# Attention over four image areas: one group of weighted values in every slot, between its second and third score, in place of two groups behind every second slot

## The chip, the cores and the metric

The kernel runs on one core of a Trainium2 chip. The metric is the device time in microseconds (us) of one execution. A core has a matrix engine (PE, with its weight loads shown apart as PEld), a vector engine (DVE), a scalar engine (ACT), a general engine (POOL) and a queue engine that issues transfers (SP). Each works through its own list of instructions in order and waits for others on semaphores.

## What is computed

```python
xa = x.reshape(b, c, S, ah, S, aw).transpose(0, 2, 4, 3, 5, 1).reshape(b, A, L, c)   # 8 batches, 4 areas, 1024 tokens, 256 channels
qkv = jnp.einsum('balc,adc->bald', xa, W_in) + b_in[None, :, None, :]
...
scores = jnp.einsum('balhd,bamhd->bahlm', q * scale, k)      # 8 heads of 32 channels
attn = jax.nn.softmax(scores, axis=-1)
o = jnp.einsum('bahlm,bamhd->balhd', attn, v).reshape(b, A, L, c)
o = jnp.einsum('balc,adc->bald', o, W_out) + b_out[None, :, None, :]
y = o + xa
...
y = (y - mu) * jax.lax.rsqrt(var + EPS) * gamma + beta       # layer norm over the channels
```

## The kernel before

There are 32 pairs of batch and area. One **turn** treats one pair, and there are turns -1 to 32, of which those from 1 on are written as a loop with two turns in its body. In a turn the scores and the softmax of the current pair are made, while the queries, keys and values of the next pair are projected and the output of the last pair is finished.

A turn has 32 **slots**, eight (one for each block of 128 keys) for each of four **steps** (a group of four heads, and one half of the queries). In slot u PE makes, for each head j of the group, one score tile of 128 keys by 512 queries (`scores`, line 637, into one of two buffers `ps_s`). ACT takes the exponential of each into `probs` (line 474), a ring of four slots. The third score tile of a slot waits for the exponential of the first, the fourth for that of the second, and the first two of the next slot for the third and the fourth: `pe.wait_ge(exp_done, p.at(N_E, c - 1))`.

Beside them PE makes in every slot two chunks of the scores of a step ahead with queries on the partitions (`max_chunk`, line 652, into `ps_m`), and DVE reduces each to its row maximum (`row_neg`, line 593). When all 16 chunks of a step are reduced, a "maxrow" transposes the maxima on PE (line 723), for the correction rows of that step's scores.

The **weighted values** of a slot are one group of four matmuls into `ps_o` (`weighted`, line 664), for four heads side by side, each on 32 columns of the array. POOL adds the exponentials of the slots of a step into `sums` (line 395); at the start of the second slot of the next step a "rowsum" on PE sums them over the keys (lines 677 and 683), DVE turns them and divides (lines 530 to 539), and line 539 empties `ps_o` into `attn`. The first group of the next step waits for that (`o_normed`).

All other work of PE hangs in a table, `FILL`: slot, place (START: ahead of the first score; MID: behind the second; END: behind the slot), kind, number, pair. Every odd slot but 1, 9, 17 and 25 has a piece at MID: a projection of queries or keys ("qk", whose result ACT and then DVE read, lines 417 and 510), of values ("v", line 422), or of the output ("outproj"). Slots 2, 10, 18 and 26 have one as well. Rowsums stand at START of 1, 9, 17, 25, maxrows at START of 5, 13, 21, 29, the mean at END of 6 and the variance at END of 10.

Of the kernel before, what the change touches and what calls it, by code (L numbers as in the profile page):

```python
# [25 lines left out]
GH = HEADS // GROUPS  # L26
STEPS = GROUPS * 2
KEYS = TOKENS // P
SLOTS = STEPS * KEYS
# [27 lines left out]
LAST, CUR, NEXT = "last", "cur", "next"  # L57
# [79 lines left out]
def build(nc, x, w_in, b_qk, b_v, w_out, b_out, gamma, beta, ident_in, out):  # L137
    with ExitStack() as ctx:
# [3 lines left out]
        def sem(name):  # L142
            return ctx.enter_context(nc.semaphore(name))
# [71 lines left out]
        exp_done = sem("exp_done")  # L215
# [398 lines left out]
        def _(pe):  # L614
# [15 lines left out]
            def scores(turn, u, j):  # L630
                p, s, t = turn.pair, u // KEYS, u % KEYS
                if t == 0 and j == 0:
                    pe.wait_ge(crows_loaded, p.at(N_CROWS, 32 * (s + 1)))
                c = GH * u + j
                if c >= 2 or LAST in turn.has:
                    pe.wait_ge(exp_done, p.at(N_E, c - 1))
                pe.matmul(ps_s[:, j % 2, :], k_stack[0:ROWS, s // 2, j, t * P:(t + 1) * P],  # L637
                          q_stack[0:ROWS, s // 2, s % 2, j, :], start=True, stop=True).then_inc(scores_done, 1)
# [18 lines left out]
            def weighted(pair, parity, u):  # L657
                s, t = u // KEYS, u % KEYS
                pe.wait_ge(exp_done, pair.at(N_E, GH * (u + 1)))
                if t == 0 and not (pair.reg is None and pair.off == 0 and s == 0):  # L660
                    pe.wait_ge(o_normed, pair.at(STEPS, s))
                for j in range(GH):
                    h = s // 2 * GH + j
                    ins = pe.matmul(ps_o[DH * j:DH * (j + 1), :], v[:, parity, t, h * DH:(h + 1) * DH],  # L664
                                    probs[:, u % PRING, j * HALF:(j + 1) * HALF],
                                    start=(t == 0), stop=(t == KEYS - 1), tile_position=(0, DH * j))
                ins.then_inc(pv_done, 1)

            def fill(turn, kind, i, whose):
                n = turn.filled(kind, i)  # L670
                pair = turn.whose(whose)
                if not (turn.edge(-1) and n == 0):
                    pe.wait_ge(x_freed, n)
                if kind == "rowsum":
                    for t in range(ADDS + 1, KEYS):
                        for j in range(GH):
                            ins = pe.matmul(ps_x[DH * j:DH * (j + 1), :], ones[:, :],  # L677
                                            probs[:, t % PRING, j * HALF:(j + 1) * HALF],
                                            start=(t == ADDS + 1), stop=False, tile_position=(0, DH * j))
                    ins.then_inc(tail_used, 1)  # L680
                    pe.wait_ge(summed, pair.at(N_SUM, 2 * ADDS * (i + 1)))
                    for j in range(GH):
                        ins = pe.matmul(ps_x[DH * j:DH * (j + 1), :], ones[:, :],  # L683
                                        sums[:, i % 2, j * HALF:(j + 1) * HALF],
                                        start=False, stop=True, tile_position=(0, DH * j))
                elif kind == "outproj":
                    half, m = i // 2, i % 2
                    pe.wait_ge(res_loaded, pair.at(N_RES, N_RES))
                    pe.wait_ge(o_normed, pair.at(STEPS, 3 + half))
                    for t in range(CT):  # L690
                        ins = pe.matmul(ps_x[:, :], wo[:, t, m * P:(m + 1) * P],  # L691
                                        attn[:, t, half * HALF:(half + 1) * HALF], start=(t == 0), stop=(t == CT - 1))
                elif kind in ("mean", "var"):
                    if kind == "var":
                        pe.wait_ge(sq_done, pair.at(CT, CT))
                    for t in range(CT):
                        src = y[:, t, :] if kind == "mean" else (square, stat_all)[t]
                        for j in range(4):
                            ins = pe.matmul(ps_x[DH * j:DH * (j + 1), 0:QUARTER], mean_w[:, :],  # L699
                                            src[:, j * QUARTER:(j + 1) * QUARTER],  # L700
                                            start=(t == 0), stop=(t == CT - 1), tile_position=(0, DH * j))
                elif kind == "qk":
                    g, qk, half = i // 4, i // 2 % 2, i % 2
                    col = qk * CHANNELS + g * P
                    pe.wait_ge(x_lo_made, pair.at(CT, CT))
                    pe.wait_ge(w_ready, pair.at(N_W, N_W))
                    for t in range(CT):
                        for k, (wt, xt) in enumerate(TERMS):
                            ins = pe.matmul(ps_x[:, :], wt[:, t, col:col + P], xt[:, t, half * HALF:(half + 1) * HALF],  # L709
                                            start=(t == 0 and k == 0), stop=(t == CT - 1 and k == len(TERMS) - 1))  # L710
                elif kind == "v":
                    pe.wait_ge(x_lo_made, pair.at(CT, CT))
                    pe.wait_ge(w_ready, pair.at(N_W, N_W))
                    for part in range(2):
                        kt = 2 * i + part
                        for t in range(CT):
                            for k, (wt, xt) in enumerate(TERMS):
                                ins = pe.matmul(ps_x[:, part * CHANNELS:(part + 1) * CHANNELS],  # L718
                                                xt[:, t, kt * P:(kt + 1) * P], wt[:, t, 2 * CHANNELS:3 * CHANNELS],
                                                start=(t == 0 and k == 0), stop=(t == CT - 1 and k == len(TERMS) - 1))  # L720
                elif kind == "maxrow":
                    pe.wait_ge(chunk_maxed, pair.at(N_CHUNK, CHUNKS * (i + 1)))
                    ins = pe.transpose(ps_x[0:CHUNKS, 0:P], row_neg[:, i % 2, :], ident[:, :])  # L723
                ins.then_inc(x_filled, 1)

            def users(turn, u, place):
                for slot, where, kind, i, whose in turn.fill:
                    if (slot, where) == (u, place):
                        fill(turn, kind, i, whose)

            def emit(turn):
                p = turn.pair
                for u in range(SLOTS):
                    users(turn, u, START)
                    for j in range(GH):
                        if CUR in turn.has:
                            scores(turn, u, j)
                        if j % 2 == 0:
                            max_chunk(turn, u, j // 2)
                        if j == 1:  # L740
                            users(turn, u, MID)
                    if u % 2 == 0:
                        for b in (u - 2, u - 1):
                            if u > 0 and CUR in turn.has:
                                weighted(p, turn.parity, b)
                            elif u == 0 and LAST in turn.has:
                                weighted(p.plus(-1), 1 - turn.parity, SLOTS + b)
                    users(turn, u, END)

            turns(pe, emit)  # L750


# [30 lines left out]
```

## Time and profile before

| | |
|---|---|
| median of 3 runs | 4988.26 us (4974.07 to 4990.09) |
| the profiled execution | 4983.18 us, span 4981.3 us |
| PE busy | 4575.7 us (92%), 24224 instructions |
| PEld busy | 2395.1 us (48%) |
| DVE, ACT, POOL busy | 3244.4 (65%), 2890.6 (58%), 3005.3 (60%) |
| mean granted TensorE clock | 0.96 |

An execution and its span differ by 1.9 us, so times can be worked out on the span. Matmuls are pipelined and their ends are modelled: what one costs in a stream is the distance from its start to the start of the next. The granted clock is given as a share of 2.4 GHz.

### The profile page before, as it was taken

The page shows a single profiled execution, that of the slowest core. Times are in us where ns is not written, and L with a number is a line of the kernel's source. Part 1 is how long each engine was busy: PE and PEld are TensorE (multiplying, and loading weights), DVE is VectorE, ACT ScalarE, POOL GpSimd, SP SyncE. Part 2 cuts the span into 40 slices and gives each one's busy share as a digit, 9 for nine tenths or more (in the row PEclk, how much of TensorE's full clock was granted, in tenths as well). Part 3 has the DMA queues.
Part 4 walks back from the last instruction along what each step waited for, and adds up shares of the span by engine and source line. Part 5 has one row for each costly group of instructions (what it writes and reads, how often), then busy time and mean ns, then how long its engine had stood idle before and what let it go on. Part 6 is the DMA issues. An engine that isn't in the chain of part 4 may idle for free.

```text
span 4981.3 us, 79421 instructions
## 1 busy us (share of the span) xinstructions
PE 4575.7 (92%) x24224; PEld 2395.1 (48%) x24224; DVE 3244.4 (65%) x3366; ACT 2890.6 (58%) x4932; POOL 3005.3 (60%) x1287
## 2 busy tenths in 40 slices
PE   6999999999999999999999999999999999999997
PEld 4544454444444444444444444445444444454442
DVE  5666666666666666666666666666666666666673
ACT  2556555565556655555555556656566565565554
POOL 1666566656665666666566656656665566566664
PEclk8999999999999999999999999999999999999998
DMA  4223133232232331332322322313323223233231
GB/s 142 59 70 83 39 81 82 61 86 67 67 82 69 75 77 44 82 81 60 99 53 66 86 70 73 77 44 82 90 65 88 46 71 82 67 79 66 55 73 39
DMA packets 173331, 358.07 MB, mean 72 GB/s; under 512 B 32992, under 2 KB 72032, under 8 KB 172896
## 3 DMA queue, kind: packets, MB, share of 16 engines
q1 hardware_dynamic: 172896, 352.58, 29.3%
q8 instruction: 236, 3.87, 0.3%
q14 instruction: 199, 1.63, 0.1%
HBM read 77.21 MB, written 38.27 MB: 23 GB/s over the span
## 4 chain that ended last, share of the span: by engine, by line
PE 77%; ACT 11%; issue 8%; ACTq 1%; SPq 1%; DVE 1%; POOL 1%; DMA 1%; POOLq 0%
PE ps_s L637 21%; PE ps_o L664 20%; PE ps_m L652 12%; ACT probs L474 9%; PE ps_x L709 7%; PE ps_x L677 4%; PE ps_x L691 4%; PE ps_x L718 4%; PE ps_x L683 2%; PE ps_x L699 1%; ACT L474 1%; POOL sums L395 1%; PE ps_x L723 1%; ACT parts L417 0%; DVE row_neg L593 0%
## 5 line engine op out<-in xcount | busy, mean ns | idle before, releaser
L593 DVE TENSOR_REDUCE row_neg<-ps_m 128x1 f32<-128x1024 f32 x2048 | 2468.4, 1216 | 1101.6 <-PE ps_m L652 1083.4
L474 ACT ACTIVATE probs<-ps_s 128x512 f32<-128x512 f32 x4096 | 2345.3, 597 | 1246.1 <-PE ps_s L637 1150.7
L395 POOL TENSOR_TENSOR sums<-sums,probs 128x1024 f32<-128x1024 f32 x1024 | 2403.3, 2377 | 133.0 <-ACT probs L474 128.0
L637 PE MATMUL ps_s<-q_stack,k_stack 98*128 98x512 f32 x4096 | 1862.8, 457 | 335.7 <-ACT probs L474 247.2
L395 POOL TENSOR_TENSOR sums<-probs 128x1024 f32<-128x1024 f32 x256 | 606.7, 2389 | 1802.4 <-ACT probs L474 1802.4
L637 PEld LDWEIGHTS ps_s<-q_stack,k_stack 98*128 98x128 f32 x4096 | 781.1, 191 | 1247.0 <-ACT probs L474 785.0
L652 PE MATMUL ps_m<-k_stack,q_stack 96*128 96x512 f32 x4096 | 1324.3, 405 | 15.4 <-DVE row_neg L593 15.3
L664 PE MATMUL ps_o<-probs,v 128*32 128x512 f32 x8192 | 1061.7, 639 | 0.0
L652 PEld LDWEIGHTS ps_m<-k_stack,q_stack 96*128 96x128 f32 x4096 | 795.7, 195 | 156.6 <-issue 41.7
L664 PEld LDWEIGHTS ps_o<-probs,v 128*32 128x32 f32 x8192 | 222.4, 113 | 534.6 <-issue 341.5
L417 ACT ACTIVATE parts<-ps_x,bqk 128x512 fp32r<-128x512 f32 x256 | 176.2, 688 | 252.3 <-PE ps_x L709 240.3
L530 DVE STREAM_TRANSPOSE stat_t<-ps_x 128x512 f32<-128x512 f32 x128 | 91.7, 717 | 297.4 <-PE ps_x L683 297.4
L691 PE MATMUL ps_x<-attn,wo 128*128 128x512 f32 x512 | 245.0, 600 | 3.5 <-DVE attn L539 2.7
L677 PE MATMUL ps_x<-probs,ones 128*32 128x512 f32 x2048 | 246.6, 599 | 0.0
L709 PE MATMUL ps_x<-x_hi,w_hi 128*128 128x512 f32 x512 | 208.3, 407 | 4.5 <-DVE parts L510 3.1
L709 PE MATMUL ps_x<-x_lo,w_hi 128*128 128x512 f32 x512 | 203.5, 397 | 0.0
L709 PE MATMUL ps_x<-x_hi,w_lo 128*128 128x512 f32 x512 | 203.2, 397 | 0.0
L510 DVE SCALAR_TENSOR_TENSOR parts<-ps_x,bqk,parts 128x512 fp32r<-128x512 f32 x256 | 189.9, 742 | 19.7 <-ACT parts L417 19.7
L432 ACT ACTIVATE max_hi<-ps_x 16x128 fp32r<-16x128 f32 x128 | 34.2, 267 | 247.7 <-PE ps_x L723 247.7
L560 DVE TENSOR_TENSOR max_lo<-ps_x,max_hi 16x128 fp32r<-16x128 f32 x128 | 35.7, 279 | 199.1 <-ACT max_hi L432 199.1
L718 PE MATMUL ps_x<-w_hi,x_hi 128*128 128x256 f32 x512 | 152.2, 297 | 8.2 <-DVE x_lo L565 4.4
L422 ACT ACTIVATE v<-ps_x 128x512 f32<-128x512 f32 x128 | 76.4, 597 | 135.7 <-PE ps_x L718 135.7
(53 smaller groups left out, 2297.6 us busy)
## 6 DMA issues: line engine op xcount, KB each, us to landing
q_stack<-parts SPq DMA_DIRECT2D x256, 256.0 KB, 4.1
k_stack<-parts SPq DMA_DIRECT2D x256, 256.0 KB, 4.4
scratch<-in_x SPq DMA_DIRECT2D x32, 1024.0 KB, 8.8
q_stack<-parts SPq DMA_DIRECT2D x256, 128.0 KB, 4.4
k_stack<-parts SPq DMA_DIRECT2D x256, 128.0 KB, 3.9
y<-in_x SPq DMA_DIRECT2D x32, 1024.0 KB, 5.1
scratch<-stat_q SPq DMA_DIRECT2D x256, 128.0 KB, 2.7
out_y<-y SPq DMA_DIRECT2D x32, 1024.0 KB, 10.7
```

The costliest lines, as they stand in the source:

```text
L395: pool.tensor_tensor(acc, first, probs[:, u % PRING, cols], ALU.add).then_inc(summed, 1)
L417: act.activation(parts[:, qk, 0, half * HALF:(half + 1) * HALF], ps_x[:, :], ACT.Identity, bias=bqk[:, 2 * g + qk:2 * g + qk + 1]).then_in ...
L474: act.activation(probs[:, u % PRING, j * HALF:(j + 1) * HALF], ps_s[:, j % 2, :], ACT.Exp, scale=SCALE).then_inc(exp_done, 1)
L510: dve.scalar_tensor_tensor(out=lo, in0=ps_x[:, :], scalar=bqk[:, 2 * g + qk:2 * g + qk + 1], in1=hi.bitcast(F32), op0=ALU.add, op1=ALU.sub ...
L593: dve.tensor_reduce(row_neg[:, step % 2, c:c + 1], ps_m[:, c % 2, :], mybir.AxisListType.X, ALU.max, negate=True).then_inc(chunk_maxed, 1)
L637: pe.matmul(ps_s[:, j % 2, :], k_stack[0:ROWS, s // 2, j, t * P:(t + 1) * P], q_stack[0:ROWS, s // 2, s % 2, j, :], start=True, stop=True) ...
L652: ins = pe.matmul(ps_m[:, c % 2, mh * HALF:(mh + 1) * HALF], q_stack[0:QROWS, g, step % 2, j, lt * P:(lt + 1) * P], k_stack[0:QROWS, g, j, ...
L664: ins = pe.matmul(ps_o[DH * j:DH * (j + 1), :], v[:, parity, t, h * DH:(h + 1) * DH], probs[:, u % PRING, j * HALF:(j + 1) * HALF], start= ...
L677: ins = pe.matmul(ps_x[DH * j:DH * (j + 1), :], ones[:, :], probs[:, t % PRING, j * HALF:(j + 1) * HALF], start=(t == ADDS + 1), stop=Fals ...
L691: ins = pe.matmul(ps_x[:, :], wo[:, t, m * P:(m + 1) * P], attn[:, t, half * HALF:(half + 1) * HALF], start=(t == 0), stop=(t == CT - 1))
L709: ins = pe.matmul(ps_x[:, :], wt[:, t, col:col + P], xt[:, t, half * HALF:(half + 1) * HALF], start=(t == 0 and k == 0), stop=(t == CT - 1 ...
L718: ins = pe.matmul(ps_x[:, part * CHANNELS:(part + 1) * CHANNELS], xt[:, t, kt * P:(kt + 1) * P], wt[:, t, 2 * CHANNELS:3 * CHANNELS], star ...
```

## The change

In each slot PE now makes one group of weighted values, that of two slots before, between the second score and the piece at MID. Before, the groups of the two preceding slots stood together behind the fourth score of every even slot. As the last group of a step now comes after the rowsum's slot has begun, the rowsum names its wait for the step's exponentials itself.

```diff
                 if kind == "rowsum":
+                    pe.wait_ge(exp_done, pair.at(N_E, GH * KEYS * (i + 1)))
                     for t in range(ADDS + 1, KEYS):
...
                         if j == 1:
+                            if u >= 2 and CUR in turn.has:
+                                weighted(p, turn.parity, u - 2)
+                            elif u < 2 and LAST in turn.has:
+                                weighted(p.plus(-1), 1 - turn.parity, SLOTS + u - 2)
                             users(turn, u, MID)
-                    if u % 2 == 0:
-                        for b in (u - 2, u - 1):
-                            if u > 0 and CUR in turn.has:
-                                weighted(p, turn.parity, b)
-                            elif u == 0 and LAST in turn.has:
-                                weighted(p.plus(-1), 1 - turn.parity, SLOTS + b)
                     users(turn, u, END)
```

Lists of PE's instructions show it at two places. The first is the end of a slot that stands ahead of a maxrow (slot 4 of a turn). Before, from the second chunk of the slot to the maxrow:

```order
L652 MATMUL ps_m<-k_stack,q_stack 128x512 [waits chunk_maxed]
L652 MATMUL ps_m<-k_stack,q_stack 128x512
L636 REGISTER_ALU
L637 MATMUL ps_s<-q_stack,k_stack 128x512 [waits exp_done]
L664 MATMUL ps_o<-probs,v 32x512 [waits exp_done]
L664 MATMUL ps_o<-probs,v 32x512 x3
L664 MATMUL ps_o<-probs,v 32x512 [waits exp_done]
L664 MATMUL ps_o<-probs,v 32x512 x3
L673 REGISTER_ALU
L722 REGISTER_ALU [waits x_freed]
L723 MATMUL ps_x<-ident,row_neg 16x128 [waits chunk_maxed]
L659 REGISTER_ALU
```

The same place of the changed kernel, from its one group on:

```order
L664 MATMUL ps_o<-probs,v 32x512 [waits exp_done]
L664 MATMUL ps_o<-probs,v 32x512 x3
L636 REGISTER_ALU
L637 MATMUL ps_s<-q_stack,k_stack 128x512 [waits exp_done]
L650 REGISTER_ALU
L652 MATMUL ps_m<-k_stack,q_stack 128x512 [waits chunk_maxed]
L652 MATMUL ps_m<-k_stack,q_stack 128x512
L636 REGISTER_ALU
L637 MATMUL ps_s<-q_stack,k_stack 128x512 [waits exp_done]
L673 REGISTER_ALU
L723 REGISTER_ALU [waits x_freed]
L724 MATMUL ps_x<-ident,row_neg 16x128 [waits chunk_maxed]
```

Between the last chunk and the maxrow that waits for its maximum stood a score and two groups; now there is the score alone.

The second is the middle of an odd slot with a projection (slot 7 of a turn), from its second score to its third. Before:

```order
L637 MATMUL ps_s<-q_stack,k_stack 128x512 [waits exp_done]
L673 REGISTER_ALU
L709 MATMUL ps_x<-x_hi,w_hi 128x512 [waits w_ready,x_lo_made,x_freed]
L709 MATMUL ps_x<-x_lo,w_hi 128x512
L709 MATMUL ps_x<-x_hi,w_lo 128x512
L709 MATMUL ps_x<-x_hi,w_hi 128x512
L709 MATMUL ps_x<-x_lo,w_hi 128x512
L709 MATMUL ps_x<-x_hi,w_lo 128x512
L636 REGISTER_ALU
L637 MATMUL ps_s<-q_stack,k_stack 128x512 [waits exp_done]
```

In the changed kernel:

```order
L637 MATMUL ps_s<-q_stack,k_stack 128x512 [waits exp_done]
L664 MATMUL ps_o<-probs,v 32x512 [waits exp_done]
L664 MATMUL ps_o<-probs,v 32x512 x3
L673 REGISTER_ALU
L710 MATMUL ps_x<-x_hi,w_hi 128x512 [waits w_ready,x_lo_made,x_freed]
L710 MATMUL ps_x<-x_lo,w_hi 128x512
L710 MATMUL ps_x<-x_hi,w_lo 128x512
L710 MATMUL ps_x<-x_hi,w_hi 128x512
L710 MATMUL ps_x<-x_lo,w_hi 128x512
L710 MATMUL ps_x<-x_hi,w_lo 128x512
L636 REGISTER_ALU
L637 MATMUL ps_s<-q_stack,k_stack 128x512 [waits exp_done]
```

The projection has got the group ahead of it; the end of the slot is unchanged. DVE, ACT, POOL and SP have the same lists in both kernels.

## Rows read from the trace of the kernel before

**Rows 1.** The page: the chain that ended last, shares by engine.
```profile
PE 77%; ACT 11%; issue 8%; ACTq 1%; SPq 1%; DVE 1%; POOL 1%; DMA 1%; POOLq 0%
```

**Rows 2.** Timeline of slots 22 and 23: start, length, engine, line, tiles, count, idle before.
```profile
2018.68 0.50 PE L637 MATMUL ps_s<-q_stack,k_stack 98*128 98x512 f32 x1 [0.53 <-ACT probs L474]
...
2020.36 0.64 PE L652 MATMUL ps_m<-k_stack,q_stack 96*128 96x512 f32 x2
2020.83 0.40 PE L637 MATMUL ps_s<-q_stack,k_stack 98*128 98x512 f32 x1
2021.16 1.93 PE L664 MATMUL ps_o<-probs,v 128*32 128x512 f32 x16
2023.02 0.50 PE L637 MATMUL ps_s<-q_stack,k_stack 98*128 98x512 f32 x1
...
2023.83 0.40 PE L637 MATMUL ps_s<-q_stack,k_stack 98*128 98x512 f32 x1
2025.44 0.40 PE L637 MATMUL ps_s<-q_stack,k_stack 98*128 98x512 f32 x1
...
2026.86 0.50 PE L637 MATMUL ps_s<-q_stack,k_stack 98*128 98x512 f32 x1 [0.32 <-ACT probs L474]
```

**Rows 3.** The chain within slot 22: start, length, what.
```profile
2019.37 0.61 ACT probs L474
...
2020.02 0.50 PE ps_s L637
```

**Rows 4.** Timeline: what follows two groups, at slot 19 and at slot 24.
```profile
2006.38 0.19 PEld L637 LDWEIGHTS ps_s<-q_stack,k_stack 98*128 98x128 f32 x1 [0.84 <-issue]
...
2029.34 1.92 PE L664 MATMUL ps_o<-probs,v 128*32 128x512 f32 x16
2031.08 1.90 PE L677 MATMUL ps_x<-probs,ones 128*32 128x512 f32 x16
```

**Rows 5.** Timeline: the end of slot 20, ahead of a maxrow.
```profile
2011.18 2.57 DVE L593 TENSOR_REDUCE row_neg<-ps_m 128x1 f32<-128x1024 f32 x2 [0.21 <-PE ps_m L652]
...
2011.86 0.63 PE L652 MATMUL ps_m<-k_stack,q_stack 96*128 96x512 f32 x2
...
2014.51 0.09 PEld L723 LDWEIGHTS ps_x<-ident,row_neg 128*16 128x16 f32 x1 [0.84 <-DVE row_neg L593]
```

**Rows 6.** Timeline: DVE and the first scores of slots 17 and 18.
```profile
1994.18 2.35 DVE L575 TENSOR_TENSOR y<-y,scratch 128x1024 f32<-128x1024 f32 x2
...
1997.55 0.50 PE L637 MATMUL ps_s<-q_stack,k_stack 98*128 98x512 f32 x1
1997.68 0.72 DVE L530 STREAM_TRANSPOSE stat_t<-ps_x 128x512 f32<-128x512 f32 x1 [1.15 <-PE ps_x L683]
...
2001.06 0.50 PE L637 MATMUL ps_s<-q_stack,k_stack 98*128 98x512 f32 x1 [0.96 <-ACT probs L474]
...
2001.43 0.67 DVE L539 TENSOR_TENSOR attn<-ps_o,inv_sum 128x512 f32<-128x512 f32 x1
```

**Rows 7.** Timeline: first scores of slots 0, 1, 25, 27, and 0 again.
```profile
1911.77 0.50 PE L637 MATMUL ps_s<-q_stack,k_stack 98*128 98x512 f32 x1 [0.32 <-ACT probs L474]
...
1919.40 0.50 PE L637 MATMUL ps_s<-q_stack,k_stack 98*128 98x512 f32 x1
...
2033.77 0.50 PE L637 MATMUL ps_s<-q_stack,k_stack 98*128 98x512 f32 x1
...
2041.62 0.50 PE L637 MATMUL ps_s<-q_stack,k_stack 98*128 98x512 f32 x1
...
2063.61 0.49 PE L637 MATMUL ps_s<-q_stack,k_stack 98*128 98x512 f32 x1 [2.10 <-issue]
```

**Rows 8.** Timeline: the middle of slot 12.
```profile
2125.29 1.28 ACT L474 ACT_TABLE_LOAD   x1
...
2127.23 0.79 PE L637 MATMUL ps_s<-q_stack,k_stack 98*128 98x512 f32 x1 [2.81 <-ACT probs L474]
```

**Rows 9.** The stretch behind it: busy of PE, PEld, DVE, ACT, POOL; PEclk, DMA.
```profile
2127.50:2134.00 6.50, 6.50 (x27) 2.53 (x28) 2.26 (x4) 2.37 (x6) 4.68 (x2) 0.63 0.30 67
```

## The prediction

> **What bounds the kernel now.** I read the page's chain first: three quarters of it are PE and 11% ACT [rows 1]. So PE's own list sets the time, with ACT's exponentials breaking in. Then I read the timeline slot by slot, since a slot is a fixed list and what waits can be seen in the distances between starts.
>
> Slots 22 and 23 are a plain pair: 2018.68, 2023.02, 2026.86, so 4.34 and 3.84 us, 8.18 together [rows 2]. PE stands idle once in each. In the odd slot the next slot's first score waits 0.32 for an exponential (in distances the wait is longer, about 0.46), because the projection has held ACT back. In the even slot the third score comes at 2020.02, right behind the end of the first exponential (2019.37 + 0.61 = 2019.98) [rows 3]; about 0.3 us is lost there. Then come fourth score, both groups, and the next slot's first score finds all exponentials done. The two groups, 2021.16 to 2023.02, are thus not only work: ACT catches up behind them.
>
> A turn takes 2063.61 - 1911.77 = 151.8 us [rows 7]; 31 such turns are nearly the whole kernel (turns 0 and 31 count as one half each beyond the 30 full ones).
>
> **Pieces of a slot** (from start to start). First to second score 0.81 (2023.02 to 2023.83), third to fourth likewise: 0.34 to the chunk, 0.47 for it (2020.36 to 2020.83). Fourth score to group 0.33 (2020.83 to 2021.16) [rows 2]. Two groups 1.74 where fp32 work of the same layout follows (2029.34 to 2031.08) [rows 4], so one is 0.87; 1.86 where a score follows [rows 2], so going back to full-width weights costs about 0.11. That weight load shows the reason: it starts together with its matmul, after 0.84 idle, though it waits for nothing [rows 4]. From a score's start to its exponential 0.69 (2018.68 to 2019.37), the exponential 0.61, release 0.04 [rows 2, 3]: 1.34 from a score to the one two behind it, if ACT is free.
>
> The Trainium skill, TensorEngine Tiling, Key Properties, says that changing the tiling mode drains TensorE. The 0.84 in [rows 4] agrees. TensorE: Matmul & The Clock Gate (step-by-step) says that weight loads are pulled ahead of running matmuls where row groups don't conflict; by that alone the returns would be free and the sum some 100 us lower, and the row speaks against it.
>
> **The changed slots.** The second score stands at 0.81, the group at 0.81 + 0.33 = 1.14, and the third score at 1.14 + 0.87 + 0.11 = 2.12.
>
> *Odd slots with a piece at MID* (12 a turn). The piece starts behind a group: 0.33 + 0.87 + 0.11 = 1.31 in place of the score's own 0.23, +1.08; with a slower first matmul, as behind any return (0.34 for 0.23), +1.18. I take +1.12. The end of the slot keeps its wait, since it is counted from the end of the piece. 12 x 1.12 = +13.4.
>
> *Plain even slots* (14, 22, 30). The first exponential is long done at 2.12: that wait is gone. Fourth score 2.93, free for the next slot at 3.16. But the next slot's first score needs the exponential of the third: 2.12 + 1.34 = 3.46. The wait has moved, not gone. 3.45 for 4.34: 3 x -0.89 = -2.7.
>
> *Even slots ahead of a maxrow* (4, 20, 28). From the second chunk's start to the end of its reduction are 1.89 (2011.86; 2011.18 + 2.57 = 2013.75), and the maxrow came at 2014.51, with 0.76 to spare only because both groups stood before it [rows 5]. Now only a score does. Chunk at 2.12 + 0.34 = 2.46, reduced at 4.35, maxrow 4.40, next slot 4.62: +0.25 each, +0.75. The maxrow wait is about 1.2 us, of which the score would have waited 0.3 anyway. Behind PE in that wait stands the whole next slot.
>
> *Slot 12.* Its third score waits for two table loads of 1.28 on ACT, 2.81 idle [rows 8]. That score's time doesn't move; the group goes into the gap. Behind it, 0.34 + 1.89 + 0.05 + 0.22 = 2.50 to the next slot in place of 0.81 + 0.33 + 1.86 = 3.00: -0.5.
>
> *Even slots ahead of a rowsum or the mean* (8, 16, 24; 6; 0). Slot 24 is 2033.77 - 2026.86 = 6.91 [rows 2, 7]. New: fourth score 2.93, + 0.33, + rowsum and return 2.69 (2031.08 to 2033.77) [rows 4, 7] = 5.95. -0.96 for each of 8, 16, 24 and 6, -3.8. Slot 0 takes 7.63 (1919.40 - 1911.77) [rows 7], since ACT converts inputs in it and delays the fourth score to about 2.8; the group fits in that delay: 7.63 - 5.95, -1.7.
>
> *Slots 1 and 25* have no piece. Slots 25 and 26 take 7.85 [rows 7]; with 26 like slot 18, 5.32 (2001.06 to 2006.38) [rows 4, 6], 2.53 are left for 25. New 3.45: +0.91 each, +1.8. Slots 9 and 17 take 3.51 (1997.55 to 2001.06) [rows 6]; ACT holds them by long activations, which hide a part of the group. Between 0 and +0.9; +0.3 each, +0.6.
>
> *Slots 2, 10, 18, 26* have a piece and had both groups behind it. The piece starts +1.12 later. From third score to the next slot: before 5.32 - 0.81 - 1.61 = 2.90 (1.61 from 2023.83 to 2025.44), now the 1.42 of slot 23 (2025.44 to 2026.86) [rows 2, 4, 6]. Added to the 1.12: -0.36, -1.45 for four. But their group is the first of a step and waits for `attn`. DVE takes 2001.43 + 0.67 - 1997.68 = 4.42 from the first transposition to it, and before that has two 1.2 us operations on y or x in slots 0, 8, 16 (2.35 from 1994.18) [rows 6]. In the changed kernel these follow the reduction that ends at 4.35, so the transposition starts at 6.75 and `attn` is there at 11.2, where the group is wanted at 5.95 + 3.45 + 1.14 = 10.5, later by what slots 9 and 17 wait. Waits of 0.6, 0.5 and 0.1; slot 26 0.45, by its second chunk: in all +1.65. Sum +0.2. Without the wait the four would gain.
>
> **Clock.** After the 2.81 idle the stretch behind was granted 0.63 on average, between the two levels 1.2 and 2.4 GHz [rows 9]; the loop's return shows 2.10 idle [rows 7], about as much as is left of the gap in the new slot 12. That gap (2.81 less a group) is followed by the maxrow's wait; I keep the drop and its price, about (1 - 0.63) x 6.5 = 2.4, and count no new ones.
>
> POOL (60% busy, by the table above) and SP have the same work, and as a step gets longer they have more time for it; if POOL's sums came late, the rowsum would wait for them by as much, four times a turn. The new wait of the rowsum is for exponentials that earlier scores have waited for: nothing.
>
> **Sum.** 13.4 - 2.7 + 0.75 - 0.5 - 3.8 - 1.7 + 1.8 + 0.6 + 0.2 = +8.0 a turn. x 31 = +250; a little less in the first and last turns, which lack pieces: +235 on 4983.2, **5220 us**, 4.7% slower. The execution worked from is 5 us below the median; both lie within the 16 us of the runs, so about 0.3% is what can be told from no change.
>
> **Rivals.**
> 1. *Half of it.* Returns to full width hidden, and the chunk's maximum earlier than I have it: 0.2 less on 16 slots is -3.2, and 1.0 less on three maxrows -3.0; 31 x 1.8 = 56 is left, 5040. If only the clock stays up in slot 12, -2.4 x 31 = -75: 5145. For it: the gap there is filled by a group. Against it: rows 4 and 5 show both costs. The Trainium skill's rule on weight loads, above, is the first half of this. Chance 0.17.
> 2. *More half-clock stretches.* The new waits at maxrows and at the first group of a step put PE idle closer together. One more drop a turn at 2.4: +75, 5295; two, 5370. Against it: each is about 1.2 at most, half of the gap behind which the fall is seen [rows 8, 9]. Chance 0.10.
> 3. *Faster.* The group fills the third score's wait in every even slot, 0.3 plus its slower start 0.1: 0.41 x 16 x 31 = -205, 4780. It decides where the next slot's first score stops waiting, so if the exponential of the third score took under 1.05 us from its score rather than 1.34. [rows 3] speaks against that. 0.07.
> 4. *No change*: gain and loss cancel. 0.03.
>
> My forecast has 0.63, its own range 5150 to 5290. With half of rivals 1 and 2 at its edges the range for 8 in 10 is 5085 to 5300. Slower by over 0.3%: 0.63 + 0.17 + 0.10 = 0.90; same 0.03; faster 0.07.
>
> **What would show it.** Plain pairs at about 8.4 us, with the even slot's first wait gone and a new one on the next first score. PE waiting for row_neg ahead of line 724, about 1.2 us, four times a turn: some 140 us in all, where DVE reductions cost it next to nothing before. Odd slots of 4.95. Waits for `attn` before some first groups. The prediction is wrong if the piece behind a group starts without the return's cost, if the maxrow waits under 0.5 us, or if the number of half-clock stretches moves much.

## The result: 3.9% slower

The changed kernel takes 5178.64 us (median of 4 runs, 5177.34 to 5178.89), the kernel before 4983.18 us in the same series (4974.07 to 4990.09). The ratio is 1.0393, 95% interval 1.0373 to 1.0413. The forecast was 5220, range 5085 to 5300.

The page of the changed kernel's profile: the span, busy times, and the chain that ended last.

```profile
span 5176.9 us, 79549 instructions
...
PE 4705.6 (91%) x24224; PEld 2287.6 (44%) x24224; DVE 3254.3 (63%) x3366; ACT 2896.2 (56%) x4932; POOL 3012.8 (58%) x1287
...
PE 69%; DVE 12%; issue 11%; ACT 6%; SPq 1%; DMA 1%; ACTq 0%; DVEq 0%
```

The engines' instructions are the same in number, and no engine is busier in share. What is new is DVE: it held 1% of the chain before [rows 1], and 12% now. Who waits for it is in the list of waits (engine, line, who was waited for: us in total, times, longest).

```profile
PE ps_s L637 <- ACT probs L474: 210.8, 457, 2.0
...
PE ps_x L724 <- DVE row_neg L593: 135.7, 128, 1.4
...
PE ps_o L664 <- DVE attn L539: 53.0, 126, 0.6
```

The maxrow waits for its last maximum 128 times, four in each of 32 turns, 135.7 us in all. A first group of a step waits for `attn` 126 times, 0.4 us each. Before, neither wait was on PE in any number.

The timeline of the changed kernel, from the end of slot 20 to the end of slot 23, answers to [rows 2] and [rows 5] (start, length, engine, line, operation; idle before it at the end).

```profile
2096.76 0.63 PE L652 MATMUL ps_m<-k_stack,q_stack 96*128 96x512 f32 x2
...
2097.43 1.23 DVE L593 TENSOR_REDUCE row_neg<-ps_m 128x1 f32<-128x1024 f32 x1 [0.91 <-PE ps_m L652]
...
2098.71 0.28 PE L724 MATMUL ps_x<-ident,row_neg 128*16 128x128 f32 x1 [1.08 <-DVE row_neg L593]
2098.80 0.49 PE L637 MATMUL ps_s<-q_stack,k_stack 98*128 98x512 f32 x1
...
2104.05 0.50 PE L637 MATMUL ps_s<-q_stack,k_stack 98*128 98x512 f32 x1 [0.53 <-ACT probs L474]
2104.39 0.62 PE L652 MATMUL ps_m<-k_stack,q_stack 96*128 96x512 f32 x2
2104.85 0.40 PE L637 MATMUL ps_s<-q_stack,k_stack 98*128 98x512 f32 x1
2105.18 1.06 PE L664 MATMUL ps_o<-probs,v 128*32 128x512 f32 x8
2106.18 0.50 PE L637 MATMUL ps_s<-q_stack,k_stack 98*128 98x512 f32 x1
...
2108.17 0.40 PE L637 MATMUL ps_s<-q_stack,k_stack 98*128 98x512 f32 x1
2108.50 1.06 PE L664 MATMUL ps_o<-probs,v 128*32 128x512 f32 x8
...
2109.49 0.19 PEld L710 LDWEIGHTS ps_x<-x_hi,w_hi 128*128 128x128 f32 x1 [0.84 <-issue]
...
2110.99 0.40 PE L637 MATMUL ps_s<-q_stack,k_stack 98*128 98x512 f32 x1
...
2112.42 0.50 PE L637 MATMUL ps_s<-q_stack,k_stack 98*128 98x512 f32 x1 [0.32 <-ACT probs L474]
```

The last chunk of slot 20 begins at 2096.76, its reduction ends at 2098.66, and the maxrow starts at 2098.71 after 1.08 us idle. Slots 22 and 23 take 8.37 us together, for 8.18 before: in slot 22 the group fills the place of the third score's wait, and in slot 23 it is plain addition, with the 0.32 idle at its end as before.

The distances between the first scores of all slots, averaged over the 30 full turns, give the whole account (us a turn, changed kernel less the kernel before):

| slots | forecast | measured |
|---|---|---|
| 12 odd slots with a piece | +13.4 | +15.7 |
| 14, 22, 30 | -2.7 | -3.0 |
| 4, 20, 28 (ahead of a maxrow) | +0.75 | +0.46 |
| 12 | -0.5 | -2.7 |
| 8, 16, 24, 6 | -3.8 | -3.7 |
| 0 | -1.7 | -2.0 |
| 1, 25 | +1.8 | +1.6 |
| 9, 17 | +0.6 | 0.0 |
| 2, 10, 18, 26 | +0.2 | 0.0 |
| a turn | +8.0 | +6.2 |

Times 31 that is 193 us; the spans differ by 195.6. Two of the rows hold more than the group's own price: of the +15.7 of the odd slots 2.0 stand in slot 13 and come from the clock (below), and in slots 0, 18 and 31 the kernel before lost time at half clock or at the loop's return that the changed kernel loses less of.

### The profile page after: what moved, and what is told of

It reads as the page before. It is cut to its first block, busy times and chain, and to the rows that moved or that the text cites. A ratio compares the mean times of both kernels' runs of the same rounds, so it can differ in the third digit from the quotient of the medians.

```text
span 5176.9 us, 79549 instructions
## 1 busy us (share of the span) xinstructions
PE 4705.6 (91%) x24224; PEld 2287.6 (44%) x24224; DVE 3254.3 (63%) x3366; ACT 2896.2 (56%) x4932; POOL 3012.8 (58%) x1287
## 4 chain that ended last, share of the span: by engine, by line
PE 69%; DVE 12%; issue 11%; ACT 6%; SPq 1%; DMA 1%; ACTq 0%; DVEq 0%
PE ps_o L664 18%; PE ps_s L637 16%; PE ps_m L652 13%; PE ps_x L710 8%; PE ps_x L692 5%; ACT probs L474 5%; PE ps_x L719 4%; DVE row_neg L593 4%; PE ps_x L678 2%; DVE attn L539 2%; DVE y L571 1%; DVE y L575 1%; PE ps_x L700 1%; DVE inv_sum L535 1%; DVE stat_t L530 1%
## 5 line engine op out<-in xcount | busy, mean ns | idle before, releaser
L664 PE MATMUL ps_o<-probs,v 128*32 128x512 f32 x8192 | 1118.6, 619 | 53.0 <-DVE attn L539 53.0
L664 PEld LDWEIGHTS ps_o<-probs,v 128*32 128x32 f32 x8192 | 162.9, 109 | 409.4 <-issue 279.0
L710 PE MATMUL ps_x<-x_hi,w_hi 128*128 128x512 f32 x512 | 239.3, 467 | 4.5 <-DVE parts L510 3.1
L710 PEld LDWEIGHTS ps_x<-x_hi,w_hi 128*128 128x128 f32 x512 | 101.5, 198 | 251.9 <-issue 232.7
L692 PEld LDWEIGHTS ps_x<-attn,wo 128*128 128x128 f32 x512 | 86.7, 189 | 171.3 <-issue 156.2
L724 PE MATMUL ps_x<-ident,row_neg 128*16 128x128 f32 x128 | 38.1, 298 | 135.7 <-DVE row_neg L593 135.7
```

What stands on the lines that cost most here:

```text
L692: ins = pe.matmul(ps_x[:, :], wo[:, t, m * P:(m + 1) * P], attn[:, t, half * HALF:(half + 1) * HALF], start=(t == 0), stop=(t == CT - 1))
```

## Experiments

Seven kernels, each timed together with the kernel before, which took 4975.27 us in the first series (the first four) and 4978.17 in the second, on another chip. The changed kernel itself was not timed in these series, so a difference against its 5178.64 us is good to some 10 us (the kernel before moved by 8 between that series and the first). The theory: the loss lies in the place, since a group behind the fourth score covers ACT's exponentials and DVE's last maximum. The rival: it lies in the splitting, which adds returns to full-width work (a return: full-width matmuls behind ones that use 32 or 16 columns). Of these a full turn has 16 in the kernel before, 42 in the changed one, 32 with one group at the end of each slot, and 26 with two groups in the middle of even slots. All edits but those of the kernels without the square root are made to the changed kernel.

**One group a slot, at the end of the slot.**

```diff
-                            if u >= 2 and CUR in turn.has:
-                                weighted(p, turn.parity, u - 2)
...
                             users(turn, u, MID)
...
+                    if u >= 2 and CUR in turn.has:
+                        weighted(p, turn.parity, u - 2)
+                    elif u < 2 and LAST in turn.has:
+                        weighted(p.plus(-1), 1 - turn.parity, SLOTS + u - 2)
                     users(turn, u, END)
```

> One group of weighted values (that of two slots before) in every slot, as in the changed kernel, but behind the fourth score, where the pairs stood before. My theory, that the cost lies in the new place (what a group hides behind the fourth score) and little in the splitting: an odd slot with a projection takes 0.81 + 1.61 + 0.70 + 1.31 = 4.43 us, a plain even one 3.47, a pair 7.90 for 8.18 before; over a turn about -2.3 us, so 4910 us, ratio to the kernel before 0.986. The rival, that one group a slot costs by the returns from 32-column to full-width work, 16 more a turn at 0.2 us or more: +3.2 us a turn, 5080, ratio 1.02.

Measured: 4819.31 us, ratio 0.9677 (0.9649 to 0.9706): faster than both kernels, and by 90 us more than expected. The timeline, first of a plain pair (slots 22, 23), then of slot 12 to the next:

```profile
1957.55 0.50 PE L637 MATMUL ps_s<-q_stack,k_stack 98*128 98x512 f32 x1
...
1961.03 0.50 PE L637 MATMUL ps_s<-q_stack,k_stack 98*128 98x512 f32 x1
...
1961.84 0.39 PE L637 MATMUL ps_s<-q_stack,k_stack 98*128 98x512 f32 x1
...
1963.44 0.40 PE L637 MATMUL ps_s<-q_stack,k_stack 98*128 98x512 f32 x1
...
1965.47 0.50 PE L637 MATMUL ps_s<-q_stack,k_stack 98*128 98x512 f32 x1
...
2059.35 0.50 PE L637 MATMUL ps_s<-q_stack,k_stack 98*128 98x512 f32 x1
...
2062.76 0.50 PE L637 MATMUL ps_s<-q_stack,k_stack 98*128 98x512 f32 x1 [2.20 <-ACT probs L474]
...
2065.13 0.50 PE L637 MATMUL ps_s<-q_stack,k_stack 98*128 98x512 f32 x1
```

3.48 + 4.44 = 7.92, as the theory had it (3.47 + 4.43). First scores start without a wait in both slots: the wait of 0.32 at the end of the odd slot is gone, and the group takes its place. The surplus is mostly in slot 12, which is 2.9 us shorter than before on average over the turns (slot 13 gives 0.5 of it back). Slot 11 now ends with a group under which ACT empties the projection, so ACT reaches its table loads earlier against PE, and PE's gap is 2.20 for 2.81 [rows 8]. The larger part is the clock. In the turn shown, the stretch behind the gap ran at full clock (the columns of [rows 9]), for 0.63 there:

```profile
2063.00:2069.50 6.50, 6.42 (x35) 3.31 (x34) 4.11 (x5) 4.49 (x9) 6.15 (x3) 1.00 0.36 84
```

In the trace's record of the granted clock, a half-clock stretch begins in slot 12 in all 31 turns of the kernel before and in 20 here; slots 12 and 13 have 6.1 us at half clock a turn there and 2.8 here. The maxrows wait for little, but a wait of another kind is longer than before (1.3 us, once):

```profile
PE ps_s L637 <- DMA q_stack<-max_lo: 9.8, 14, 1.8
...
PE ps_x L724 <- DVE row_neg L593: 2.6, 8, 1.4
```

It stands ahead of slot 24, whose scores need the correction rows of the maxrow of slot 21: slot 23 takes 4.44 without it and 4.82 on average. That transfer comes too late at times now that the slots are shorter.

**Both groups in every even slot, between second and third score.**

```diff
                         if j == 1:
+                            if u % 2 == 0:
+                                for b in (u - 2, u - 1):
+                                    if u > 0 and CUR in turn.has:
+                                        weighted(p, turn.parity, b)
+                                    elif u == 0 and LAST in turn.has:
+                                        weighted(p.plus(-1), 1 - turn.parity, SLOTS + b)
                             users(turn, u, MID)
```

> Both groups stay together in every even slot, but stand between its second and third score. It changes the place alone. My theory: plain even slots 4.2 us (for 4.34), slots ahead of a maxrow 5.4 (for 4.37), waits for attn of 0.6 to 1.6 before the first group of a step: +6.5 us a turn, 5185 us, ratio 1.04, nearly all of the changed kernel's loss with none of its splitting. The rival (splitting costs): within 1% of the kernel before.

Measured: 5183.43 us, ratio 1.0419 (1.0392 to 1.0445). The place, without the splitting, costs what the change costs. It is not the place alone, though: ahead of the rowsums, the mean, the variance and the maxrows, the groups no longer share their return with the work behind them, which makes 10 returns more a turn. These are not what it loses by: the slots ahead of a rowsum or the mean (0, 6, 8, 16, 24) are all shorter than before, by 0.06 to 1.0 us, while those ahead of the maxrows of slots 5, 21 and 29 are 1.0 longer each, and the first slots of the steps that wait for `attn` (2, 10, 18, 26) 6.4 together, half-clock stretches behind the waits included. Its waits:

```profile
PE ps_x L724 <- DVE row_neg L593: 139.1, 128, 1.4
...
PE ps_o L664 <- DVE attn L539: 83.5, 102, 1.3
```

The two experiments together decide between theory and rival: splitting without the new place, with 16 returns more than before, gains 3.2%; the new place without splitting, with 10 more, loses 4.2%.

**The piece ahead of the group.**

```diff
                         if j == 1:
+                            users(turn, u, MID)
                             if u >= 2 and CUR in turn.has:
                                 weighted(p, turn.parity, u - 2)
                             elif u < 2 and LAST in turn.has:
                                 weighted(p.plus(-1), 1 - turn.parity, SLOTS + u - 2)
-                            users(turn, u, MID)
```

> The changed kernel with the piece at MID ahead of the group, so that the group stands between the projection and the third score and ScalarE can empty the projection under it. My theory: the next first score comes 0.38 us behind the fourth rather than 0.73 (seven slots with qk by 0.35 to 0.55, v slots by 0.26), and the waits for attn before a step's first group (about 2 us a turn) vanish: -5.9 us a turn against the changed kernel, 4995 us, ratio to the kernel before 1.00. If the loss is in the number of returns to full width, which stays the same, it is like the changed kernel: 1.04.

Measured: 5032.72 us, ratio 1.0111 (1.0081 to 1.0141): 146 us better than the changed kernel, 38 short of what was expected. Slot 26, from the second score on, and ACT's emptying of its projection:

```profile
2057.37 0.40 PE L637 MATMUL ps_s<-q_stack,k_stack 98*128 98x512 f32 x1
2057.61 0.39 PE L710 MATMUL ps_x<-x_hi,w_hi 128*128 128x512 f32 x1
...
2059.07 1.06 PE L664 MATMUL ps_o<-probs,v 128*32 128x512 f32 x8
2060.06 0.50 PE L637 MATMUL ps_s<-q_stack,k_stack 98*128 98x512 f32 x1
...
2060.87 0.89 PE L637 MATMUL ps_s<-q_stack,k_stack 98*128 98x512 f32 x2
```
```profile
2059.18 0.69 ACT L417 ACTIVATE parts<-ps_x,bqk 128x512 fp32r<-128x512 f32 x1 [0.76 <-PE ps_x L710]
```

ACT works from 2059.18 to 2059.87, under the group, and the fourth score and the next slot's first stand in one row: no idle between them. Of the 126 waits of a group for `attn` 3 are left, 1.6 us in all. The waits of the maxrows stay (137.3 us). Most of the missing 38 us is a new wait: the output projection of slot 27 comes too soon behind the piece of slot 26, which DVE hasn't emptied. Slot 27 is 0.9 us longer for it, 28 us in all.

```profile
PE ps_x L692 <- DVE parts L510: 19.9, 31, 0.7
```

**The maxrow behind the second score.**

```diff
-    (5, START, "maxrow", 1, CUR), (5, MID, "outproj", 3, LAST), (6, END, "mean", 0, LAST),
+    (5, SECOND, "maxrow", 1, CUR), (5, MID, "outproj", 3, LAST), (6, END, "mean", 0, LAST),
...
                         if j == 1:
+                            users(turn, u, SECOND)
...
-                    if kind == "maxrow" and (u, place) == (slot, 0):
+                    if kind == "maxrow" and (u, place) == (slot, 1):
```

> The changed kernel with the maxrow behind the second score of its slot, ahead of the group, in place of ahead of the first score; ScalarE and VectorE read it one exponential and one reduction later. My theory: the slots ahead of it fall from 4.5 to 3.3 us, its own slot grows by about 0.25: -0.95 x 4 = -3.8 us a turn, 5060 us, ratio 1.016. If the wait for the maxima hides something else, the time stays at 5179.

Measured: 5036.29 us, ratio 1.0115 (1.0088 to 1.0142), 142 us better than the changed kernel for the 118 expected. Slots 4, 20 and 28 take 3.33 us for 4.5, slots 5, 21 and 29 0.34 more each. The maxrow now shares its return with the group behind it, 4 returns fewer a turn, so a small part of the gain is theirs. What is left of the wait is on the weight load, hidden:

```profile
PEld ps_x L724 <- DVE row_neg L593: 20.2, 99, 0.2
```

**Without the square root,** in the kernel before and in the changed one.

```diff
-                    act.activation(std_col[:, :], stat_t[:, 0:QUARTER:32], ACT.Sqrt, bias=eps[:, 0:1]
+                    act.activation(std_col[:, :], stat_t[:, 0:QUARTER:32], ACT.Identity, bias=eps[:, 0:1]
```

> The kernel before, with a copy with bias (no table) in place of the square root of the layer norm's variance; the square root is left out of the result. The two table loads in slot 12 vanish with it. My theory: slot 12 falls from 9.4 to 4.4 us and no half-clock stretch follows, and slot 18's short ones go too: -5.2 us a turn, 4825 us, ratio to the kernel before 0.967. If the clock had cost nothing there, only the gap of 2.7 us would be won: 4900.

> The changed kernel with the same edit; the square root is left out of the result. My theory: slot 12 falls from 6.5 to 4.5 and slot 13 from 7.0 to 5.05 us, -4.0 us a turn, 5055 us, ratio to the kernel before 1.015, and to the other kernel of this pair 1.048: without gap and clock in slot 12 the change loses more (about 230 us), since both gave the changed kernel an advantage there. If the clock in slot 12 were what the change loses by, this pair would be equal.

Measured: 4822.15 us, ratio 0.9684 (0.9664 to 0.9704), and 5050.16 us, ratio 1.0138 (1.0114 to 1.0162). One to the other is 1.047, 228 us. Without the square root, first the kernel before, the first scores of slots 12 and 13; then the changed one, those of slots 12, 13 and 14:

```profile
1906.49 0.50 PE L637 MATMUL ps_s<-q_stack,k_stack 98*128 98x512 f32 x1 [0.32 <-ACT probs L474]
...
1910.84 0.48 PE L637 MATMUL ps_s<-q_stack,k_stack 98*128 98x512 f32 x1
```
```profile
2009.00 0.50 PE L637 MATMUL ps_s<-q_stack,k_stack 98*128 98x512 f32 x1 [0.32 <-ACT probs L474]
...
2013.50 0.50 PE L637 MATMUL ps_s<-q_stack,k_stack 98*128 98x512 f32 x1
...
2018.54 0.50 PE L637 MATMUL ps_s<-q_stack,k_stack 98*128 98x512 f32 x1 [0.32 <-ACT probs L474]
```

Slot 12 is 4.35 us in the one, 4.50 in the other. So the square root with its gap and clock costs the kernel before about 156 us (4978 - 4822) and the changed one about 128 (5179 - 5050): the kernel loses by the change in spite of slot 12, not through it.

**One group a slot, at the place that suits the slot.**

```diff
+EARLY = (0, 6, 8, 12, 14, 16, 22, 24, 30)
...
+                            if u in EARLY:
+                                group(turn, u)
                             users(turn, u, MID)
...
+                    if u not in EARLY:
+                        group(turn, u)
                     users(turn, u, END)
```

> One group a slot, behind the fourth score as in the faster kernel of the first series, but between second and third score in slots 0, 6, 8, 12, 14, 16, 22, 24 and 30, where no maxrow comes next, no piece stands at MID, and no first group of a step (in 12 because of its gap). My theory: 0.16 x 3 + 0.07 x 3 + 0.06 on the plain, rowsum and mean slots, 0.8 in slot 0 and 0.5 in slot 12: -2.0 us a turn, 4757 us, ratio to the kernel before 0.955. If any group away from the end of its slot costs, it is slower than the 4819 us of the first series.

Measured: 4754.61 us, ratio 0.9548 (0.9529 to 0.9567), the fastest kernel here: 4.5% below the one before and 8.2% below the changed one. Slot 12 of it:

```profile
1894.71 0.50 PE L639 MATMUL ps_s<-q_stack,k_stack 98*128 98x512 f32 x1
...
1895.86 1.06 PE L666 MATMUL ps_o<-probs,v 128*32 128x512 f32 x8
1898.13 0.50 PE L639 MATMUL ps_s<-q_stack,k_stack 98*128 98x512 f32 x1 [1.21 <-ACT probs L476]
...
1900.42 0.28 PE L726 MATMUL ps_x<-ident,row_neg 128*16 128x128 f32 x1 [1.08 <-DVE row_neg L595]
```

The gap of 2.81 has shrunk to 1.21, by a group in it and by one ahead of it, at the end of slot 11. In the plain slots (14, 22, 30), where nothing waits behind the end of a slot, the group between second and third score is better by 0.15 us. The forecast was met to 2 us, but its terms were not: slot 0 gave 1.5 us against the kernel with all groups at the end, the 0.8 expected and 0.7 more, since the half-clock stretches in it are gone but for 2; and slot 13 took 0.5 back, as a half-clock stretch falls into it in 13 turns.

## Why the prediction was right

- *The bound* was right: PE's list, with waits read from the distances. Within the table's kinds, all but slots 0, 9, 12, 13, 17 and 31 were met within some 0.2 us a slot. Slots 2, 10, 18 and 26 were met in sum (0.0 for +0.2) by some luck: 0.4 of it is a half-clock stretch in slot 18 of the kernel before, which the forecast left out.
- *Pieces of a slot.* First to second score 0.80, second to third 1.33 in slot 22 (1.31 worked out), so the return to full width costs what [rows 4] showed. In e.g. slot 23 second to third takes 2.82 for 1.61 before, +1.21, near the upper of the two values; +1.12 was taken. Ten odd slots outside 13 and 31 give +1.19 each. The Trainium skill (TensorEngine Tiling, Key Properties) states that a change of the tiling mode drains TensorE, and gives no price. The trace agrees: in slot 23 the weight load of the projection behind the group is issued at 2109.49, after 0.84 idle without a wait. The prediction's reading of the rule on weight loads was loose. As given there it asks for row groups that don't conflict, and the group's tiles (128*32) use the rows that the projection's (128*128) use, so by that condition alone the returns would not be free, and the first half of rival 1 had less for it than was said.
- *Plain even slots.* The third score's wait went, as said. The new one at the next first score is about 0.15 us, not 0.29: the exponential of a score behind a group starts 0.54 after it rather than 0.69. Hence -3.0 for -2.7.
- *Maxrow.* Right in place, number and size: 1.08 idle (I had 1.2), 135.7 us in all (140). Moving it away gave 142 us, with what it does in slots 12 and 13 and its 4 returns fewer.
- *First group of a step.* The waits for `attn` are there, 0.4 on average, as forecast.
- *Slots 9 and 17* were mis-sized, +0.6 for 0.0. They take 3.44 and 3.51 us in both kernels: the group fits whole under ACT's long activations. That these set the length is read from the timeline; no kernel here leaves them out.
- *Clock.* The sum kept it equal; this term was mis-sized too. The changed kernel's mean granted clock is 0.976 for 0.960. In slot 12:

```profile
2053.07 0.50 PE L637 MATMUL ps_s<-q_stack,k_stack 98*128 98x512 f32 x1 [0.32 <-ACT probs L474]
...
2057.09 0.50 PE L637 MATMUL ps_s<-q_stack,k_stack 98*128 98x512 f32 x1 [1.82 <-ACT probs L474]
...
2059.38 0.28 PE L724 MATMUL ps_x<-ident,row_neg 128*16 128x128 f32 x1 [1.08 <-DVE row_neg L593]
2059.47 0.50 PE L637 MATMUL ps_s<-q_stack,k_stack 98*128 98x512 f32 x1
```

  1.82 idle, then 1.08; and the stretch behind them (busy of each engine, then PEclk, third from the end) was granted 0.75 on average:

```profile
2059.40:2066.10 6.70, 6.37 (x24) 3.14 (x24) 2.34 (x4) 2.74 (x6) 5.31 (x3) 0.75 0.37 84
```

  So the fall persists, as assumed, but comes a slot later: slot 12 is 2.7 shorter and slot 13 about 2.0 longer than its like, together -0.7 (forecast -0.5). What I did not see is that the other falls vanish: those behind slot 17, in 8 turns, worth 0.4 us a turn in slot 18, and those behind the loop's return. The forecast took slot 0 from a turn without either (7.63 us; 8.68 on average). At the return slots 31 and 0 together are 4.3 us longer than otherwise in the kernel before and 2.2 in the changed one, by idle time and clock together: 0.9 a turn. In all this is 1.3 a turn, 40 us, of the 1.8 a turn by which the forecast was too high.
- *Rivals.* "More half-clock stretches" went the other way: 397 us at half clock before, 255 in the changed kernel. "Half of it" fails on both its halves. "Faster" rested on the next first score not waiting; that wait is indeed small, but in odd slots, ahead of maxrows and at first groups the rest came back, as the second experiment shows.

## What to carry to other kernels

A burst of one engine's work can be a cover: before it is spread out, list what the other engines finish under it, and who asks for that next. Here even spreading gained (4819 us) while each part stayed where something would be waited for, and choosing the place slot by slot gained more (4755 us). A piece whose result another engine must empty did better ahead of work that nobody waits for than behind it (5033 us for 5179). No kernel here combines it with the moved maxrow.

## What the runs showed of the hardware

In the kernel before, PE stood idle at the loop's return 14 times, up to 2.6 us, for nothing that the profile shows ([rows 7] has one), and in each of the 14 turns slot 0 then had a half-clock stretch and took 9.5 us or more, for 7.63 otherwise. From its list of waits:

```profile
PE ps_s L637 <- issue: 31.9, 14, 2.6
```

The changed kernel has no such wait on PE, but its return isn't free. Here ACT comes late: its first exponential starts 2.18 us after its score, where 0.69 is usual, and PE waits for it and the next.

```profile
2150.86 0.49 PE L637 MATMUL ps_s<-q_stack,k_stack 98*128 98x512 f32 x1 [0.90 <-ACT probs L474]
...
2153.04 0.60 ACT L474 ACTIVATE probs<-ps_s 128x512 f32<-128x512 f32 x1 [2.32 <-PE ps_s L637]
...
2153.69 0.50 PE L637 MATMUL ps_s<-q_stack,k_stack 98*128 98x512 f32 x1 [0.62 <-ACT probs L474]
```

Slots 31 and 0 together, over a return and otherwise: 15.7 and 11.4 us before, 13.2 and 11.0 in the changed kernel, whose slot 0 was granted the full clock. PE's own wait is back, 14 times each, in the kernels with both groups in the middle of even slots (32.7 us), with groups at the end (19.0) and with places by slot (20.1); in the last a half-clock stretch follows in 2 of the 14 turns only. The ones with a piece or a maxrow moved in the changed kernel haven't got it. Why it is shorter in some is open; no run here was made for it.

The half clock followed 2.81 us of idle in slot 12 of the kernel before in 31 of 31 turns, and 2.0 to 2.6 us at the loop's return in 14 of 14. With groups at the end it followed the gap of slot 12 (2.20 us in every full turn) in 20 of 31, so the gap's length alone doesn't decide it.
